# Stacking query and key rows in 12 transfers a step instead of 24, by interleaving the copies

**Profile.** One profiled execution on the slowest core, in us unless ns is written; L12 is line 12 of the kernel. 1 busy time (PEld: TensorE's weight loads), 2 busy tenths in 40 slices (PEclk: granted clock), 3 DMA queues, 4 the chain that ended last, 5 costly groups with the idle time before them and its releaser, 6 DMA issues. The chain is left out here.

```text
span 1025.9 us, 28210 instructions
## 1 busy us (share of the span) xinstructions
PE 942.3 (92%) x8672; PEld 781.6 (76%) x8672; DVE 704.7 (69%) x1543; ACT 648.3 (63%) x1425; POOL 548.3 (53%) x688
## 2 busy tenths in 40 slices
PE   4348989999999999999999999999999999999864
PEld 3336777888888888888888888888888888887653
DVE  4335567777777777777777777777777777777442
ACT  1214667677667776767776767777677777766631
POOL 3513455566565565556656665565555666563441
PEclk9758999999999999999999999999999999999986
DMA  6642343454544544444445554444444445543230
GB/s 181 200 180 84 112 135 98 138 155 142 158 147 144 150 149 137 128 140 141 150 145 158 156 151 146 149 149 143 133 132 137 150 143 157 161 136 96 85 111 31
DMA packets 128651, 142.04 MB, mean 138 GB/s; under 512 B 18439, under 2 KB 119383, under 8 KB 128599
## 3 DMA queue, kind: packets, MB, share of 16 engines
q1 hardware_dynamic: 128598, 141.40, 44.9%
HBM read 76.80 MB, written 13.67 MB: 88 GB/s over the span
## 5 line engine op out<-in xcount | busy, mean ns | idle before, releaser
L1044 DVE TENSOR_REDUCE mx<-SN 128x2 f32<-128x512 f32 x512 | 329.2, 685 | 99.2 <-PE SN L502 95.3
L822 ACT ACTIVATE pt<-ST 128x512 f32<-128x512 f32 x512 | 276.6, 594 | 83.0 <-PE ST L498 81.0
L498 PE MATMUL ST<-qst,kst 50*128 50x256 f32 x1024 | 190.3, 308 | 10.9 <-ACT pt L822 2.8
L502 PE MATMUL SN<-kst,qst 49*128 49x256 f32 x1024 | 189.5, 310 | 8.4 <-DVE mx L1044 8.0
L498 PEld LDWEIGHTS ST<-qst,kst 50*128 50x128 f32 x1024 | 138.0, 188 | 60.5 <-issue 29.7
L502 PEld LDWEIGHTS SN<-kst,qst 49*128 49x128 f32 x1024 | 136.7, 190 | 10.0 <-DVE mx L1044 8.8
L479 PE MATMUL PV<-pt,vaug 128*32 128x256 f32 x2048 | 124.9, 385 | 0.0
L693 POOL TENSOR_TENSOR ss<-xsin,ss 128x512 fp32r<-128x512 f32 x32 | 41.5, 1296 | 133.3 <-ACT ss L804 130.6
L479 PEld LDWEIGHTS PV<-pt,vaug 128*32 128x32 f32 x2048 | 60.3, 110 | 45.3 <-ACT pt L822 6.2
L693 POOL TENSOR_TENSOR x2T<-x2f,x2T 128x512 fp32r<-128x512 f32 x32 | 41.1, 1285 | 88.7 <-ACT x2T L804 88.7
L415 PE MATMUL M<-lwp,x2T 128*128 128x320 f32 x384 | 69.0, 315 | 1.0 <-DVE ob L1174 1.0
(11 more groups left out here) (132 smaller groups left out, 2044.0 us busy)
## 6 DMA issues: line engine op xcount, KB each, us to landing
qst<-qp SPq DMA_DIRECT2D x384, 64.0 KB
kst<-kp SPq DMA_DIRECT2D x384, 64.0 KB
lwp<-lws SPq DMA_DIRECT2D x32, 640.0 KB, 6.8
xsin<-in_xsT SPq DMA_DIRECT2D x32, 512.0 KB, 3.5
adw<-in_wad SPq DMA_DIRECT2D x32, 322.5 KB, 4.1
pm<-in_pmask SPq DMA_DIRECT2D x32, 257.0 KB, 3.0
xr<-in_x SPq DMA_DIRECT2D x32, 256.0 KB, 4.2
out<-ob SPq DMA_DIRECT2D x32, 256.0 KB, 2.1
```

The source lines that it names most:

```text
L498: keys = nc.tensor.matmul(ST[e][:, half * S:half * S + S], kst[par][lo_:lo_ + 50, pair, half * P:half * P + P], qst[par][lo_:lo_ + 50, pai ...
L502: rows_ = nc.tensor.matmul(SN[e][:, half * S:half * S + S], qst[odd][hi_:hi_ + 49, pair, half * P:half * P + P], kst[odd][hi_:hi_ + 49, pa ...
L822: nc.scalar.activation(pt[:, g, :, j, :], ST[s % 2][:].rearrange("p (h q) -> p h q", h=2), ACT.Exp, scale=SCALE).then_inc(sem("exp_done"), 1)
L1044: nc.vector.tensor_reduce(out=mx[odd][:, :, 8 * (s // 8) + PH * (1 - s % 2) + s // 2 % PH], in_=SN[s % 2][:].rearrange("p (h k) -> p h k", ...
```

**Timings so far.**

| | us |
|---|---|
| median of 3 runs (lowest, highest) | 1026.55 (1025.27, 1029.62) |
| profiled execution, its own time | 1027.74 |
| its span, first to last instruction | 1025.9 |
| TensorE busy / weight loads busy | 942.3 / 781.6 |
| VectorE / ScalarE / GpSimd busy | 704.7 / 648.3 / 548.3 |

**Task.**

```python
def layer0(x, side, seq_len):            # per batch item
    q = ((side + b_self) @ Wq + bq)      # 256 x (16 heads x 16)
    k = ((x + b_prev) @ Wk + bk)
    k_self = ((side + b_self) @ Wk + bk)
    v, v_self = x @ Wv + bv, side @ Wv + bv
    score = q @ k.T * SCALE              # per head, 256 x 256
    score = where(key_index < seq_len, score, -inf)
    w = softmax(concat([score, (q * k_self).sum(-1) * SCALE]))
    return (w[:-1] @ v + w[-1] * v_self) @ Wo + bo
x = x + layer0(x, side, seq_len)
x = x + adapter(x, language)             # two small products, layer norm
x = x + x @ W[subject].T + b[subject]
x = x + pooled_attention(x, kind)
```

**Patch.** The copies are interleaved: feature row d of copy r goes to partition 4d + r of a head's 64. So the partitions of one copy are those from r in steps of four, over both heads of a pair, and one transfer fills them for four pairs, 128 KB out of all 128 partitions of `qp` or `kp`. For this the columns of the query and key projections are ordered by half first and head second. The fourth place of each group, 4d + 3, is free: `ONES` becomes 3 and `MROW` 63, and the others are set to zero. The maxima contract 63 rows and the exponentials 64, not 49 and 50. Since ones are no longer what the memset leaves, a row of ones is stored to HBM beside the mask rows, and four broadcast transfers put it into the `ONES` rows of both `qst` and the `MROW` rows of both `kst`; SP issues them ahead of its wait for `ready`, after waits for `saved` and the memsets. TensorE waits for them once, before step −1. VectorE has one memset more for that row.

```diff
-SK = 16 * (2 * (3 + 3) + 1)
-ONES = 0
-ROW = 1
-MROW = 49
+SK = 16 * (3 + 3 + 1)
+ONES = 3
+MROW = 63
+EVERY = 4
...
-        mrows = hst[0:B, :]
+        mrows = hst[0:B + 1, :]
...
-            sp.wait_ge(sem("mask_split"), 1)
+            sp.wait_ge(sem("mask_split"), 2)
             sp.dma_start(mrow_d, mrows.bitcast(F32)).then_inc(saved, 16)
...
             def stack_q(half, b, par):
...
-                for e in range(2):
-                    for r in range(3):
-                        row = 64 * e + ROW + 16 * r
-                        sp.dma_start(qst[par][row:row + 16, pairs, :].bitcast(F32),
-                                     qp[r % 2][at, e, :].bitcast(F32)).then_inc(sem(f"stack{half}"), 16)
+                for r in range(3):
+                    sp.dma_start(qst[par][r:P:EVERY, pairs, :].bitcast(F32),
+                                 qp[r % 2][:, half, :].bitcast(F32)).then_inc(sem(f"stack{half}"), 16)
...
             def stack_k(half, b, par):
...
-                for e in range(2):
-                    for r in range(3):
-                        row = 64 * e + ROW + 16 * r
-                        sp.dma_start(kst[par][row:row + 16, pairs, :].bitcast(F32),
-                                     kp[r // 2][at, e, :].bitcast(F32)).then_inc(sem(f"stack{half}"), 16)
+                for r in range(3):
+                    sp.dma_start(kst[par][r:P:EVERY, pairs, :].bitcast(F32),
+                                 kp[r // 2][:, half, :].bitcast(F32)).then_inc(sem(f"stack{half}"), 16)
...
+            sp.wait_ge(saved, 32)
+            sp.wait_ge(sem("pool_set"), 4)
+            sp.wait_ge(sem("kst1_set"), 1)
+            for i in range(2):
+                sp.dma_start(qst[i][ONES:P:64, :, :].bitcast(F32),
+                             mrow_d[B:B + 1, :].unsqueeze(1).to_broadcast([2, PAIRS, S])).then_inc(sem("ones"), 16)
+                sp.dma_start(kst[i][MROW:P:64, :, :].bitcast(F32),
+                             mrow_d[B:B + 1, :].unsqueeze(1).to_broadcast([2, PAIRS, S])).then_inc(sem("ones"), 16)
             sp.wait_ge(ready, 1)
             load_other(2)
             load_other(3)
...
-                                                        kst[par][lo_:lo_ + 50, pair, half * P:half * P + P],
-                                                        qst[par][lo_:lo_ + 50, pair, :], start=True, stop=True)
+                                                        kst[par][lo_:lo_ + MROW + 1, pair, half * P:half * P + P],
+                                                        qst[par][lo_:lo_ + MROW + 1, pair, :], start=True, stop=True)
...
-                                                         qst[odd][hi_:hi_ + 49, pair, half * P:half * P + P],
-                                                         kst[odd][hi_:hi_ + 49, pair, :], start=True, stop=True)
+                                                         qst[odd][hi_:hi_ + MROW, pair, half * P:half * P + P],
+                                                         kst[odd][hi_:hi_ + MROW, pair, :], start=True, stop=True)
...
+            pe.wait_ge(sem("ones"), 64)
             steps(pe, step)
...
-            nc.vector.memset(kst[1][:].bitcast(F32), 1.0).then_inc(link, 1)
+            nc.vector.memset(kst[1][:].bitcast(F32), 0.0).then_inc(sem("kst1_set"), 1)
...
+            nc.vector.memset(hst[B:B + 1, :].bitcast(F32), 1.0).then_inc(sem("mask_split"), 1)
...
     order = np.array([(2 * (PH * half + p) + e) * DH + d
-                      for e in range(2) for half in range(2) for d in range(DH) for p in range(PH)])
+                      for half in range(2) for e in range(2) for d in range(DH) for p in range(PH)])
```

More of the change, by code:

```diff
@@ L222, in block4 @@
         lbs_d = nc.dram_tensor("lbs", [SUBJ, NX], F32, kind="Internal").ap()
-        mrow_d = nc.dram_tensor("mrows", [B, S], F32, kind="Internal").ap()
+        mrow_d = nc.dram_tensor("mrows", [B + 1, S], F32, kind="Internal").ap()
         lwst = [lwp[:, :, :, :], flat[:, 4096:4096 + 2 * NC2 * NX].rearrange(
@@ L307, in stack_q @@
             def stack_q(half, b, par):
-                at, pairs = slice(64 * half, 64 * half + 64), slice(PH * half, PH * half + PH)
+                pairs = slice(PH * half, PH * half + PH)
                 sp.wait_ge(saved, 32)
@@ L678, in _ @@
         def _(pool):
-            fixed = ((qst[0][:].bitcast(F32), 1.0), (kst[0][:].bitcast(F32), 1.0), (mhalf[:], -0.5),
-                     (qst[1][:].bitcast(F32), 1.0))
+            fixed = ((qst[0][:].bitcast(F32), 0.0), (kst[0][:].bitcast(F32), 0.0), (mhalf[:], -0.5),
+                     (qst[1][:].bitcast(F32), 0.0))
             for n, (part, value) in enumerate(fixed):
@@ L979, in _ @@
                 nc.vector.memset(vaug[i][:, :, :, DH:DH + 1], 1.0).then_inc(link, 1)
-            n_link[0] += 5
+            n_link[0] += 4
             dve.wait_ge(link, n_link[0])
@@ L984, in _ @@
             after(nc.vector.tensor_copy(lenf[:], leni[:]))
-            nc.vector.tensor_scalar(mrows, kid, lenf[:, 0:1], NEG, ALU.is_ge, ALU.mult).then_inc(sem("mask_split"), 1)
+            nc.vector.tensor_scalar(hst[0:B, :], kid, lenf[:, 0:1], NEG, ALU.is_ge, ALU.mult).then_inc(sem("mask_split"), 1)
+            nc.vector.memset(hst[B:B + 1, :].bitcast(F32), 1.0).then_inc(sem("mask_split"), 1)
             for n in ("q", "k", "v", "o"):
```

**Forecast.** TensorE bounds the loop, SP's order of issues the set-up, stacking waits ramp and tail. Set-up −5.5, ramp −1.5, tail −2.2 and memset +0.15 sum to −9.05: 1018.7 from 1027.74, 1017.5 at the median; range 1012 to 1025.

**Outcome.** Change in run time: -1.5%.

The changed kernel takes 1012.71 us (median of 4 runs, 1011.63 to 1013.13) against 1028.09 for four runs of the kernel before: a ratio of 0.9849, 95% interval 0.9817 to 0.9881. It is 1.5% faster. It had little more than half of the size: the profiled span fell from 1025.9 to 1009.8, by 16.1 us, where the working had 9.05.

A forecast was written before the change was run, and what follows sets the result against it.

The forecast's parts named there:

- The price of an issue: Wherever SP issues stacking transfers: one of 128 KB takes 0.6 us like one of 64 KB, bounds 0.566 and 1.19.
- C: Rival: a stacking transfer of twice the data takes twice as long to issue, 1.19 us; total 1026.7, chance 0.08.
- rival A: In the set-up, the engines moving data set the time, not the issues; set-up 1.5 us shorter, total 1022.5, chance 0.10.
- Set-up: Up to VectorE's first maxima: halved issues let SP send weight loads earlier; −5.5 us, between 0 and −6.3.
- The late start: Early set-up: ones transfers make SP's next load 4.2 us late, hidden by SP's idle time; cost nothing.
- B: Rival: the set-up's load delayed by the ones transfers is not hidden, costing 4.2 us; total 1021.7, chance 0.07.
- The score matmuls: On TensorE: contracting 64 and 63 rows instead of 50 and 49 costs nothing.
- D: Rival: the wider contraction costs TensorE time in the loop, slower by over 0.5%; up to 1140, chance 0.06.
- Ramp: Ahead of the loop: six fewer issues end TensorE's wait for `mput0`; −1.5 us, between 0 and −2.
- a gain well over 10 us: Sign: it would mean that ramp waits taken for VectorE's or ScalarE's were SP's.
- Loop: In the steps: SP loses twelve issues, 7.1 us a step, and nothing comes of it; margin under 0.6 us.
- Tail: Behind the loop: TensorE's 1.73 us wait for keys goes, half clock behind might too; −2.2 us, between −0.5 and −3.4.

The follow-up runs named there:

- Experiments 2: Changed kernel with merged 128 KB transfers only for item 0 in the set-up, split 64 KB ones in the steps; 1019.51 us, 0.9919 to the kernel before.
- experiment 3: Changed kernel with split 64 KB transfers for item 0 in the set-up, merged 128 KB ones for all other items; 1018.88 us, 0.9908 to the kernel before.
- experiment 1: Changed kernel's layout only: each 128 KB transfer split by head into two of 64 KB, 24 a step; 1024.9 us, 0.9961 to the kernel before.
- Experiment 7: Changed kernel with item 0's stacks moved behind weights 5 and 7, and the ones transfers behind weight 7; 1017.42 us, 0.9896 to the kernel before.
- experiment 6: Changed kernel with item 0's stacks moved from behind weights 2 to 5 to behind weights 5 and 7; 1010.82 us, 0.9825 to the kernel before.
- experiment 5: Changed kernel with 8 KB dummy copies ahead of the second half's keys: eight in step 5, ten in 28, six in 29; 1027.21 us, one run.
- (4): Kernel before with the second half's keys issued ahead of its maxima, still 24 transfers a step; 1022.64 us, 0.9948 to the kernel before.

**Why the prediction was right, and too small.**

**The price of an issue** was right: 0.594 us, so C fell. Experiments 2 and 3 against experiment 1 turn issues alone into time, with the data and the layout unchanged. The rule of the Trainium skill ("DMA: Bandwidth & Descriptors", section "Issuing engines are not separate DMA queues") that starting a transfer is usually small beside it does not agree with this case: by rival A the set-up would have given 1.5 us, and it gave 4.8.

**Set-up: 5.5 forecast, 4.8 measured**, and 64.20 for the first maxima instead of 63.6. The mechanism and the chain were right. The issue side moved the last load by 4.82, not 6.3, mainly because three issues at 49.16 took 2.96, not 2.11; then its landing took 3.60 instead of 2.94, and what follows was as much shorter. So rival A is in it to a small part: the share rose from 0.68 to 0.73, and a load landed 5.44 us after its issue.

**The late start** was hidden, as argued: the third fold's load at 34.55, and GpSimd at 36.80 without a wait (B fell). Experiment 7 shows the cover's other end: put late enough, the same four transfers cost 6.9 us at the first maxima (68.80 against 61.92 in experiment 6). **The score matmuls** cost nothing (D fell). A group of weight loads, after:

```profile
L502 PEld LDWEIGHTS ST<-qst,kst 64*128 64x128 f32 x1024 | 136.3, 186 | 55.4 <-issue 23.7 <-ACT pt L827 5.9 <-DVE mx L1050 5.3
```

TensorE in order of time in the loop, after:

```profile
306.83 0.28 PE L502 MATMUL ST<-qst,kst 64*128 64x256 f32 x1
...
306.95 0.28 PE L502 MATMUL ST<-qst,kst 64*128 64x256 f32 x1
```

**Ramp: 1.5 forecast, 5.0 measured.** Up to the mark of step 0 it was 2.2, of which experiment 3 shows that it is the issues. For a gain well over 10 us the prediction had named waits in the ramp that were SP's; they make 0.7 us of the difference, and the loop most of it. The other 2.8 came in step 1, and the prediction's term had none of it: it took TensorE's one wait and not the clock behind it. But this part isn't all the change's. In the profiles of experiments 1, 2, 3, 5 and 6 step 1 took 21.5 to 22.0 us, 22.0 with the layout alone; in that of experiment 7, which has merged steps as well, 20.1. The stretch of the span around the mark of step 0, after:

```profile
84.00:88.00 4.00, 3.05 (x29) 2.52 (x29) 2.58 (x4) 3.93 (x9) 1.29 (x1) 0.97 0.01 4
```

The same stretch in experiment 5, which is the same kernel up to there:

```profile
84.00:88.00 4.00, 3.44 (x22) 2.52 (x21) 2.44 (x4) 3.57 (x9) 1.28 (x1) 0.50 0.01 4
```

Clock 0.97 in one execution and 0.50 in the other, and 20.11 against 21.81 us for step 1. So some 1.1 us of it are left at the lower clock, about 0.9 with the layout alone, and 1.7 are the clock of some executions, this one among them; its own time, 1011.63, is 1.1 below the median, too. For the kernel before there is one profile only, so how its step 1 varies is not known.

**Loop: 0 forecast, 5.4 measured.** This is the step that failed: "Nothing comes of it". It was read from one late step, where TensorE had no wait, and from the stretch from 300 to 900 us; the margin that it found, under 0.6 us, is missing in steps 4, 7 and 8, which lie ahead of 300. There TensorE reached the keys first. At 262.21 the last keys were usable 2.8 us after SP's last issue of them (255.59 and 3.81 us), where later in the loop it is 1.9; in steps 4 and 8 the six issues themselves took 4.98 and 5.07 us, not 3.8. Why they were slower there stays open. The waits themselves, 0.60, 0.88 and 0.85, are 2.3 us of the 5.4; the rest is, by the clock of those stretches, TensorE at the lower level behind two of them. The experiments show the links: free the keys and the waits go (4); delay the keys and they come, with the clock (5); split the transfers and two of the three are back (1). But experiment 1 also shows that the issues account for 1.5 of the 5.4 us and that 3.9 went without saving one, because behind its shorter waits the clock stayed at 1.00; why they were shorter and why it stayed is not shown.

**Tail: 2.2 forecast, 0.9 measured.** The wait for keys went, and VectorE set the next start, as the working had it. But the half clock behind it stayed (stretches of the span, after):

```profile
920.00:922.00 2.00, 2.00 (x11) 2.00 (x12) 1.93 (x6) 0.84 (x4) 0.00 (x0) 0.63 0.86 284
922.00:924.00 2.00, 2.00 (x14) 1.55 (x13) 1.01 (x4) 1.39 (x3) 1.28 (x5) 0.52 0.33 112
```

In experiment 6 the same stretch ran at 1.00, and step 31 took 26.23 us, not 27.66. It gave that back later in the last steps, with the clock at 0.50 from 944 to 950, where the changed kernel's was at 0.50 only from 948 to 950. With the 1.5 us that its step 1 lost to the clock, this is why its span gained only 0.5. So the tail's 0.9 is a figure of this execution, too.

**What was luck.** The total stayed within the range only because the loop's 5.4 us, forecast as nothing, and the ramp's 3.5 more were partly offset by a set-up and a tail that gave 2.0 less than forecast. And 1.7 us of the profiled 16.1 are the clock of one step in one execution.

**What to carry to other kernels.**

When transfers are shorter than the time to issue them, merge them, and look for the gain at every place where an engine waits for the last one of a queue. When merging needs another layout, run the layout alone as well: here it was 0.4 of the 1.5%. A margin is to be read over all steps of a loop, its first turns above all, and not from one step and a mean: here three steps of 32 held a third of the gain. A short wait of TensorE is to be priced with the clock in the stretch behind it; at an engine that has no slack 0.9 us became 2.4.

**What the runs showed of the hardware.**

The issue time of a transfer between partitions on SP hardly depends on its size: 0.56 us for 8 KB, 0.59 for 64 and 128 KB. Six transfers of 64 KB that write 16 rows in steps of four, and read both halves of the partitions in turn, landed 0.4 us sooner behind the last issue than six that write 16 neighbours and read one half (1.52 against 1.92, from step 9 to step 28); which of the two does it was not run. And two executions that are the same program up to there differ by 1.7 us in one step, at a granted clock of 0.97 and of 0.50, so that a single profile's gain in such a step is worth only as much as a second profile confirms.
